# One list of work for all engines, against finer segments and a list for each engine, in a four-layer kernel

## The diff under test

`ORDER` becomes `ORDERS`, a list for each of four engines. Segments are cut finer: a norm into statistics and application, a pair of scans into single ones, the projections into six, an MLP's products into quarters, keys, queries and values of L2 and L3 into segments of their own. The banks are given out in the order of TensorE's list. The statistics of the norms get tiles for each stream. TensorE waits for V ahead of the first product that reads it (step `LAG_PV`, 3) and not ahead of step 0. The segment `y_rk` (`kk` and `rr`) is cut in two, and on ScalarE the tanh table or the gelu table serves the second, none is asked for ahead of the first.

```diff
@@ the lists @@
-ORDER = [
-    "x_turn2", "y_norm", "x_qkv1", "y_turn", *steps_of(1, 0, 1), "y_shift", *steps_of(1, 2, 3), "y_maa",
-    *steps_of(1, 4, 4), "y_x5 0", *steps_of(1, 5, 5), "y_x5 1", *steps_of(1, 6, 6), "y_x5 2", *steps_of(1, 7, 7),
-    "y_proj 0", "y_x5 3", *steps_of(1, 8, 9), "y_x5 4", *steps_of(1, 10, 11), "x_half1", *steps_of(1, 12, 12),
-    "y_proj 1", *steps_of(1, 13, 13), "x_out1", "y_proj 2", "x_kv2", "x_turn3", "y_rep 0", "x_q2", "y_proj 3",
-    *steps_of(2, 0, 1), "y_rep 1", "y_p 0", *steps_of(2, 2, 3), "y_col 0", "y_rep 2", "y_p 1", *steps_of(2, 4, 4),
-    "y_col 1", "y_rep 3", *steps_of(2, 5, 6), "y_p 2", *steps_of(2, 7, 7), "y_bonus", *steps_of(2, 8, 8), "x_half2",
-    "x_out2", "y_p 3", "y_col 2", "y_col 3", "x_turn4", "y_mean", "x_fc", "y_var", "x_proj", "y_gate", "x_kc3",
-    "x_turn5", "y_wo", "x_qkv3", *steps_of(3, 0, 2), "y_turn2", *steps_of(3, 3, 4), "y_mix_k", *steps_of(3, 5, 6),
-    "y_mix_r", *steps_of(3, 7, 11), "x_half3", *steps_of(3, 12, 13), "x_out3", "y_rk", "x_turn6", "y_kv", "x_m1",
-    "x_m2",
-]
+def parts_of(segment, first=0, last=3):
+
+    return [f"{segment} {k}" for k in range(first, last + 1)]
+
+
+
+ORDERS = {
+    "PE": [
+        "x_turn2", "x_qkv1", "y_turn", *steps_of(1, 0, 5), "y_maa", *steps_of(1, 6, 6), "y_x5 0", "y_x5 1",
+        "y_x5 2", *steps_of(1, 7, 8), "y_x5 3", *steps_of(1, 9, 9), "y_proj 0", "y_x5 4", *steps_of(1, 10, 10),
+        "x_half1", *steps_of(1, 11, 13), "y_proj 1", "x_out1", "y_proj 2", "y_proj 3", "y_proj 4", "x_v2 0",
+        "x_k2", "x_v2 1", "x_turn3", "y_rep 0", "x_q2", "y_proj 5", *steps_of(2, 0, 1), "y_rep 1",
+        *steps_of(2, 2, 3), "y_col 0", "y_rep 2", "y_col 1", "y_rep 3", *steps_of(2, 4, 7), "y_bonus",
+        *steps_of(2, 8, 8), "x_half2", "x_out2", "y_col 2", "y_col 3", "x_turn4", "y_mean",
+        *parts_of("x_fc", 0, 3), *parts_of("x_proj", 0, 1), "y_var", *parts_of("x_proj", 2, 3), "x_kc3",
+        "x_turn5", "y_wo", "x_k3", "x_q3", *parts_of("x_v3", 0, 1), *steps_of(3, 0, 2), "y_turn2",
+        *steps_of(3, 3, 12), "x_half3", *steps_of(3, 13, 13), "x_out3", "y_kk", "y_rr", "x_turn6", "y_kv",
+        *parts_of("x_m1", 0, 3), *parts_of("x_m2", 0, 3),
+    ],
+    "ACT": [
+        "x_turn2", "y_norm", "x_qkv1", "y_turn", *steps_of(1, 0, 5), "y_maa", *steps_of(1, 6, 9), "y_proj 0",
+        *steps_of(1, 10, 13), "y_proj 1", "x_out1", "y_proj 2", "y_proj 3", "x_norm1", "y_proj 4", "x_k2",
+        *parts_of("x_v2", 0, 1), "x_turn3", "y_rep 0", "y_proj 5", "x_q2", *steps_of(2, 0, 0), "y_rep 1",
+        *steps_of(2, 1, 2), "y_rep 2", *steps_of(2, 3, 3), "y_rep 3", *steps_of(2, 4, 8), "x_out2", "x_turn4",
+        "y_mean", *parts_of("x_fc", 0, 3), "y_var", "y_gate", "x_turn5", "y_wo", "x_k3", "x_q3",
+        *parts_of("x_v3", 0, 1), *steps_of(3, 0, 2), "y_turn2", *steps_of(3, 3, 13), "x_out3", "y_kk", "y_rr",
+        "x_turn6", *parts_of("x_m1", 0, 3),
+    ],
+    "DVE": [
+        "x_turn2", "y_norm", "y_norm1", *steps_of(1, 0, 4), "y_shift", *steps_of(1, 5, 6), "y_x5 0",
+        *steps_of(1, 7, 7), "y_x5 1", *steps_of(1, 8, 9), "y_x5 2", *steps_of(1, 10, 11), "y_x5 3",
+        *steps_of(1, 12, 13), "y_x5 4", "x_out1", "x_norm1", "x_norm2", "y_rep 0", "y_scan 0", "y_ruk",
+        "y_scan 1", "y_silu", *steps_of(2, 0, 1), "y_rep 1", "y_scan 2", "y_scan 3", *steps_of(2, 2, 3),
+        "y_rep 2", "y_scan 4", "y_scan 5", *steps_of(2, 4, 4), "y_rep 3", *steps_of(2, 5, 8), "y_scan 6",
+        "y_scan 7", "x_out2", "y_bonus", "x_norm3", "y_att", "y_mean", "y_var", "y_gate", "x_proj", "y_wo",
+        "y_norm2", "x_k3", *steps_of(3, 0, 5), "y_turn2", *steps_of(3, 6, 6), "y_mix_k", *steps_of(3, 7, 11),
+        "y_mix_r", *steps_of(3, 12, 13), "x_out3", "x_norm4", "y_kv", "x_m2",
+    ],
+    "POOL": [
+        "x_turn2", "x_qkv1", "y_x5 0", "y_x5 1", "y_x5 2", "y_x5 3", "y_x5 4", "x_k2", "y_p 0", "y_p 1",
+        "y_p 2", "y_p 3", "x_q2", "y_p 4", "y_p 5", "y_p 6", "y_p 7", "x_fc", "x_k3", *steps_of(3, 1, 1),
+        *steps_of(3, 3, 3), "x_out3", "y_kk",
+    ],
+}
 
...
@@ run @@
-        def run(engine, segments, counts=(), fresh=None):
+        def run(engine, order, segments, counts=(), fresh=None):
 
             def tile(x, y):
                 if fresh is not None:
                     fresh()
-                for segment in ORDER:
+                for segment in order:
                     kind, part = (segment.split() + [None])[:2]
                     j = x if kind[0] == "x" else y
-                    if j is not None and kind in segments:
+                    if j is not None:
                         segments[kind](j) if part is None else segments[kind](j, int(part))
...
@@ GpSimd: products of the scans @@
-            def y_p(j, r):
-
+            def y_p(j, n):
+
+                r, k = n // SCANS, n % SCANS
                 c = ROUNDS[r][0]
                 pool.wait_ge(*taken(j, "r"))
-                for k in range(SCANS):
-                    pool.wait_ge(sig["scanned"], nth(j, "scanned", r * SCANS + k + 1))
-                    v = scan[r % 2][:, k * DD:(k + 1) * DD, :, 0:L]
-                    pool.tensor_tensor(v, v, by_seq(rT[:, c])[:, None].to_broadcast([P, DD, NB, L]), ALU.mult)\
-                        .then_inc(sig["p"], 1)
-
-            def y_rk(j):
+                pool.wait_ge(sig["scanned"], nth(j, "scanned", n + 1))
+                v = scan[r % 2][:, k * DD:(k + 1) * DD, :, 0:L]
+                pool.tensor_tensor(v, v, by_seq(rT[:, c])[:, None].to_broadcast([P, DD, NB, L]), ALU.mult)\
+                    .then_inc(sig["p"], 1)
+
+            def y_kk(j):
...
@@ ScalarE @@
             def x_out1(j):
                 inverse_root(j, "x", 1)
+
+            def x_norm1(j):
                 inverse_root(j, "x", 2)
...
+                elif part == 3:
                     whole(j, ("v",), vT[:])
+                elif part == 4:
                     whole(j, ("r",), rT[:])
                 else:
                     table(TANH_EXP)
...
-            def y_rk(j):
-                table(GELU_TANH)
+            def y_kk(j):
                 whole(j, ("kk",), kkT[:], ACT.Relu)
+
+            def y_rr(j):
+                table(TANH_EXP, GELU_TANH)
                 whole(j, ("rr",), rr_tok, ACT.Tanh, src=by_block(bank("rr")[:]), scale=0.5)
 
...
@@ TensorE @@
             def x_att1(j, part):
-                if part == 0:
+                if part == LAG_PV:
                     pe.wait_ge(*taken(j, "v1"))
                 attention(j, 1, part, score1, value1)
...
                     pe.wait_ge(sig["mask_rows"], nth(j, "mask_rows", 1))
+                if part == LAG_PV:
                     for p in range(NP):
                         pe.wait_ge(*taken(j, "v2", p))
...
+            def mlp_product(j, name, w, hidden_of, part):
+
+                if part == 0:
+                    pe.wait_ge(*spare(j, name))
+                p, first = part // 2, part % 2 * MI // 2
+                for m in range(first, first + MI // 2):
+                    if p == 0 and m % MH == 0:
+                        pe.wait_ge(*taken(j, hidden_of, m // MH))
+                    ins = pe.matmul(bank(name)[:, p * E:(p + 1) * E], hT[:, m, p * P:(p + 1) * P], w[:, m],
+                                    start=m == 0, stop=m == MI - 1)
+                if part == 3:
+                    ins.then_inc(fills(name), 1)
+
+            def x_proj(j, part):
+                mlp_product(j, "proj", proj_w, "fc", part)
 
...
             def x_att3(j, part):
                 if part == 0:
                     pe.wait_ge(*taken(j, "q3"))
+                if part == LAG_PV:
                     for p in range(NP):
                         pe.wait_ge(*taken(j, "v3", p))
...
@@ VectorE @@
-                for k in range(SCANS):
-                    dve.wait_ge(*taken(j, "vrep", r, k))
-                    line = scan[r % 2][:, k * DD:(k + 1) * DD].rearrange("p d b t -> p (d b t)")
-                    dve.tensor_tensor_scan(line, decay[:, c].rearrange("p d b t -> p (d b t)"), line, 0.0, ALU.mult, ALU.add)\
-                       .then_inc(sig["scanned"], 1)
-
-            def y_col(j, r):
-                if r == len(ROUNDS) - 1:
-                    dve.wait_ge(*taken(j, "bon"))
-                    dve.wait_ge(*full(j, "att"))
-                    dve.tensor_tensor(attT[:], by_chunk(bank("att")[:]), bonv[:], ALU.add).then_inc(drains("att"), 1)
+
+            def y_scan(j, n):
+                r, k = n // SCANS, n % SCANS
+                c = ROUNDS[r][0]
+                dve.wait_ge(*taken(j, "vrep", r, k))
+                line = scan[r % 2][:, k * DD:(k + 1) * DD].rearrange("p d b t -> p (d b t)")
+                dve.tensor_tensor_scan(line, decay[:, c].rearrange("p d b t -> p (d b t)"), line, 0.0, ALU.mult, ALU.add)\
+                   .then_inc(sig["scanned"], 1)
+
+            def y_att(j):
+                dve.wait_ge(*taken(j, "bon"))
+                dve.wait_ge(*full(j, "att"))
...
             def x_out1(j):
```

(139 more changed lines are left out.)

120 lines of the change are left out of this document (56 added, 64 removed).

## The computation

```python
# L0: a recurrent layer (state of 8x8 for each of 32 heads) and its feed-forward
xn = ln(x); sx = shift(xn) - xn
xxx = tanh((xn + sx * maa_x) @ maa_w1)                    # five mixes: w, k, v, r, g
x5 = xn + sx * (maa_stack + xxx @ maa_w2)
w = exp(-exp(time_decay + tanh(x5_w @ decay_w1) @ decay_w2)); r, k, v = x5_r @ Wr.T, x5_k @ Wk.T, x5_v @ Wv.T
g = silu(x5_g @ Wg.T)
att[t] = r[t] . (u * k[t] v[t] + s);  s = k[t] v[t] + w[t] * s       # the scan
x = x + groupnorm(att) * g @ Wo.T
xn2 = ln(x); x = x + sigmoid(xr @ ffn_Wr.T) * (square(relu(xk @ ffn_Wk.T)) @ ffn_Wv.T)
# L1: grouped attention on ctx (8 key heads), then x = ln(out @ Wo + bo + x)
# L2: ln, attention on ctx (16 heads, mask), residual; ln, gelu MLP (256 -> 1024 -> 256), residual
# L3: queries and residual from x, keys and values from ctx and x; rmsnorm, gelu MLP, residual
```

## Baseline

| | |
|---|---|
| time, median of 3 (lowest, highest) | 2726.96 us (2725.39, 2731.61) |
| the profiled execution's own time | 2712.12 us |
| its span in the trace | 2710.4 us |
| PE busy | 2277.1 us (84%) |
| DVE busy | 1331.5 us (49%) |
| ACT busy | 1190.6 us (44%) |
| POOL busy | 670.8 us (25%) |
| mean granted clock of TensorE | 0.927 of full speed |
| chain that ended last | PE 44%, issue 28%, DVE 18%, ACT 5%, POOL 4% |
| ACT_TABLE_LOAD on ACT | 131, mean 1283 ns |

### Profiler output for the unedited kernel

How to read it: one execution, slowest core, us unless ns; L and a number is a source line. 1 busy time by engine, 2 the same in 40 slices (tenths; PEclk the granted TensorE clock), 3 DMA queues, 4 the chain that set the end, 5 groups by cost and what they waited for, 6 DMA issues and landing times.

```text
span 2710.4 us, 44893 instructions
## 1 busy us (share of the span) xinstructions
PE 2277.1 (84%) x15620; PEld 1562.3 (58%) x15620; DVE 1331.5 (49%) x2611; ACT 1190.6 (44%) x2492; POOL 670.8 (25%) x557
## 2 busy tenths in 40 slices
PE   4688978888888888988888888888888889888877
PEld 3356655565566555655565566655665566556645
DVE  2463454536545464454635545464454644545442
ACT  2344534435444444434444444444444445344343
POOL 3231221313212231231312213132131312213111
PEclk8699999899998989999899998999989899898989
DMA  6000000000000000000000000000000000000000
GB/s 171 13 6 5 17 5 17 1 5 16 5 17 1 15 7 5 17 5 15 3 5 17 5 17 1 13 9 5 17 5 13 5 5 17 5 17 1 3 2 5
DMA packets 82574, 34.76 MB, mean 13 GB/s; under 512 B 61892, under 2 KB 81640, under 8 KB 82408
## 3 DMA queue, kind: packets, MB, share of 16 engines
q1 hardware_dynamic: 80676, 30.85, 4.4%
q10 hardware_dynamic: 1732, 1.27, 0.2%
HBM read 27.91 MB, written 4.19 MB: 12 GB/s over the span
## 4 chain that ended last, share of the span: by engine, by line
PE 44%; issue 28%; DVE 18%; ACT 5%; POOL 4%; DVEq 1%; ACTq 0%; POOLq 0%
PE bank L1054 18%; DVE mx L1665 5%; PE bank L1403 5%; DVE scan L1604 3%; PE bank L1107 3%; PE bank L1279 3%; DVE probs L1669 2%; PE bank L1436 2%; PE bank L1347 2%; DVE scan L1597 2%; PE bank L1205 2%; PE bank L1323 2%; PE bank L1076 2%; POOL b_tok L688 1%; PE bank L1285 1%
## 5 line engine op out<-in xcount | busy, mean ns | idle before, releaser
L920 ACT ACTIVATE probs<-probs 128x512 f32<-128x512 f32 x320 | 201.3, 629 | 396.0 <-DVE probs L1669 396.0
L728 POOL TENSOR_TENSOR arena<-arena,head 128x512 f32<-128x512 f32 (+1 forms) x128 | 172.3, 1372 | 658.6 <-ACT arena L797 386.9
L1205 PE MATMUL bank<-ident,probs 128*128 128x128 f32 x1280 | 237.7, 315 | 84.8 <-ACT probs L920 60.6
L1205 PEld LDWEIGHTS bank<-ident,probs 128*128 128x128 f32 x1280 | 163.7, 158 | 245.6 <-issue 131.5
L1665 DVE TENSOR_REDUCE mx<-bank 128x8 f32<-128x512 f32 (+1 forms) x320 | 218.7, 683 | 169.7 <-PE bank L1323 84.5
L703 POOL TENSOR_TENSOR scan<-scan,rT 128x512 f32<-128x512 f32 x128 | 205.2, 1623 | 220.2 <-DVE scan L1604 220.2
L797 ACT ACTIVATE probsT<-bank 128x512 f32<-128x512 f32 x320 | 188.2, 588 | 156.4 <-PE bank L1205 156.3
L1669 DVE TENSOR_TENSOR probs<-bank,mx 128x512 f32<-128x512 f32 x320 | 221.1, 691 | 25.8
L1656 DVE TENSOR_TENSOR b_tok<-bank,b_tok 128x512 f32<-128x512 f32 x64 | 44.2, 691 | 367.1 <-PE bank L1403 278.5
L776 ACT ACT_TABLE_LOAD x131 | 168.1, 1283 | 14.5 <-issue 12.2
L990 ACT ACTIVATE arena<-bank,vec 128x256 f32<-128x256 f32 x256 | 107.5, 471 | 146.1 <-PE bank L1054 145.9
(11 more groups left out here) (234 smaller groups left out, 4267.0 us busy)
## 6 DMA issues: line engine op xcount, KB each, us to landing
Kaug<-in_mask_Bx1xSxS_ff SPq DMA_DIRECT2D x64, 128.0 KB, 2.5
x_tok<-in_x SPq DMA_DIRECT2D x16, 256.0 KB, 2.7
ctx_tok<-in_ctx SPq DMA_DIRECT2D x16, 256.0 KB, 2.7
out<-b_tok SPq DMA_DIRECT2D x16, 256.0 KB, 2.2
m_w<-in_L_xattn_mlp_w SPq DMA_DIRECT2D x2, 1024.0 KB
fc_w<-in_L_xattn_fc_w SPq DMA_DIRECT2D x1, 1024.0 KB
proj_w<-in_L_xattn_proj_w SPq DMA_DIRECT2D x1, 1024.0 KB
crow<-in_ctx SPq DMA_DIRECT2D x32, 4.0 KB
```

What stands on the lines that cost most here:

```text
L728: pool.tensor_tensor(block_keys(layer, p, c, of_pair), src[:, :, None, :].to_broadcast(shape), head4[:, None, :, None].to_broadcast(shape) ...
L920: act.activation(slot, slot, ACT.Exp).then_inc(sig[f"exp{layer}"], 1)
L1205: ins = pe.transpose(bank("T", layer, n)[:, m * P:(m + 1) * P], probs[n % 3][:, m * P:(m + 1) * P], ident[:])
```

## Expected

The prediction took TensorE to bound the kernel through its short waits. Gains of 4, 2 and 3 us less 3.5 us make 5.5 us for each of 15 passes, some 82 us: 2727 - 82 = 2645 us, range 2585 to 2710 us.

## Timing with the edit

Faster: a run takes 6.0% less time than it did.

The changed kernel takes 2562.47 us (median of 4, 2553.09 to 2566.33) where the kernel before takes 2726.18 us on the same chip. The ratio is 0.9397, with a 95% interval of 0.9361 to 0.9434: it is 6.0% faster, by 164 us. The profiled execution took 2553.09 us, 159 us less than the profiled one of before.

A forecast was written before the change was run, and what follows sets the result against it.

The forecast's parts named there:

- 4 us for L3's attention: L3's attention: VectorE's sx work three steps later removes most of TensorE's 2.14 us wait and the slow stretch behind, about 4 us.
- 2 us for V and the table: Wait for V (0.99 us) moves behind the first scores; without a table load, kk's 1.79 us wait shrinks; together about 2 us.
- 3 us for L1 and L2: L1 and L2: shift later, single scans behind softmax steps, put at 3 us by likeness to L3's attention.
- 3.5 us off for new waits: Waits appearing elsewhere, since a piece put later is read later: 3.5 us set against the gains of a pass.
- TensorE bounds the kernel: Whole kernel: TensorE bounds it through short waits, about 23 us of a 160 us pass, some busy time at low clock.
- The other side: Before L1's and L2's norms: VectorE's mix and scans each lengthen TensorE's wait by 2 us, about 2765 us; slower 0.15.

## Looking back

### Why the prediction was wrong

The main cause: of the 10.5 us that each of 15 passes lost, 5.4 us are in L2's attention, which became shorter (30.1 to 24.7 us) mostly because TensorE's clock no longer falls there. It had 11.2 us of a pass at half clock before and 0.5 us after; the same 192 products kept TensorE busy for 23.8 us before and 19.2 us after, and idle time fell by 0.8 us only. With the lists of that stretch put back on all four engines, and nothing else, the stretch was back at 30.1 us and the kernel 60 +- 16 us slower. The forecast had 5.5 us of a pass and 2645 us; measured were 10.5 us and 2562 us, below the range of 2585 to 2710 us.

The forecast added up 4 us for L3's attention, 2 us for V and the table, and 3 us for L1 and L2, and took 3.5 us off for new waits. The traces have 0.1 us for L3's attention with its wait for V, 1.6 us for the stretch with kk, 8.9 us for L1 and L2, and nothing to take off, since every stretch is counted with its new waits. So the term for L1 and L2 was 5.9 us of a pass too small, the amount taken off 3.5 us too large, and the first two terms together 4.3 us too large. That these errors partly cancel, and the miss is no bigger, is luck. Step by step:

1. *TensorE bounds the kernel, through short waits and the low clock behind them.* Right: its products are the same, and the time fell with its idle time (23.0 to 17.9 us of a pass) and its time at the low clock (20.7 to 15.0 us).
2. *The shift of L0 put three steps later in L3's attention saves the wait of 2.14 us and the slow stretch behind it, 4 us of a pass.* Here the mechanism failed. The wait went, but the shift's difference (sx) and the mix then delayed a later softmax step, a wait of 1.72 us arose, and the clock was low for longer behind it (10.6 us of a pass, before 5.7 us). The stretch took 26.6 us before and 26.5 us after. With VectorE's list of that stretch alone put back the kernel took 2556.4 us, the same within 14 us. The 4 us were not out of reach: in the one pass of 15 in which the clock stayed full behind the new wait, the stretch took 23.0 us.
3. *V later and no table load ahead of kk: 2 us of a pass.* Nearly right in sum. The stretch with kk became 1.6 us shorter, and with the gelu table alone put back ahead of kk the wait returned and the kernel was 20 +- 14 us slower. The wait for V only shrank from 0.99 to 0.70 us: the first scores of L3 are written to the PSUM banks that V's products were written to, so they wait for the same copies, wherever the code waits for V. That follows from the plan of the banks and the trace; it wasn't run.
4. *The same moves in L1 and L2: 3 us of a pass, by likeness.* This is the term of the sum that was furthest off, and the one that carried the time below the range: 3.5 and 5.4 us were measured, 8.9 us in all. In L2 a wait of 3 us for the gate stood ahead of or inside a stretch at half clock in all 15 passes, and with the new lists the clock stayed full in 14 of 15. What was at stake there, 11.2 us of a pass at half clock, was twice what L3's attention had (5.7 us). ScalarE's list alone put back cost 33 +- 15 us, VectorE's alone 22 +- 15 us; TensorE's and GpSimd's were not put back alone. In L1 half of the gain was not a wait: three mixes of L0, which had been spread between attention steps, stand next to each other in TensorE's own list and run at the same time, twelve products in 1.15 us. Made to use the same rows they took 2.85 us and the kernel 27 +- 15 us more.
5. *3.5 us of a pass lost to waits elsewhere.* Too much was taken off. Such waits did arise (1.60 us ahead of L2's scores, 1.72 us in L3, 1.27 us for the last products of the scan), but idle time is net of them 5.0 us of a pass lower.
6. *The other side: longer waits for the normed tokens, to 2765 us.* They did not arise. From L1's last product with Wo to the query of L2 it took 12.0 us before and 12.3 us after, and the stretch of L2's norm 5.9 and 6.0 us.

The effects of the three runs add up to 107 us of 164 us (60 for L2's lists, 27 for the mixes, 20 for the table), if they may be added, which no run shows. The rest was not isolated. By the traces part of it is 1.2 us of a pass less idle time in L1's attention, and part the clock in the other stretches, which changes as soon as one stretch changes.

### What to carry to other kernels

In a kernel whose matmul engine makes short waits all the time, count a wait with the low clock that may follow it: look at the granted clock and the time of a repeated product before and behind the wait, and allow for a move that leaves the same work in the next step to make a new wait with a slow stretch of its own. A list for each engine paid here where one engine's part of a segment can go ahead of the others': the gate's tanh and the state copies on ScalarE sooner (33 +- 15 us, with that engine's list), a bias on GpSimd away from VectorE's scans (seen in the traces, not timed by itself). And products that use few rows of the array belong next to those that use other rows.

### What the hardware showed

Products of 32 rows each, on different rows and next to each other, ran together: twelve in 1.15 us, and 2.85 us when all read the same rows. The Trainium skill, "TensorE: Matmul & The Clock Gate", section "Part 3: Packing small matmuls — row/col tiling", says that small matmuls, each on tiles of 32 rows and columns of its own, run concurrently in the same array; the run agrees.

The granted clock fell behind waits much shorter than the 3.00 us for the gate: behind two of 1.13 and 0.93 us with 1.1 us of work between them (ScalarE's list put back; 0.75 over 27.8 us), and behind one of 1.72 us in L3's attention, while after 1.60 and 1.20 us in L2's attention of the changed kernel it stayed at 1.00 in 14 of 15 passes. The same waits did not always do the same: behind that wait of 1.72 us the clock stayed full in one pass of 15. Idle time alone doesn't tell it either: 3.1 us of idle time went with a clock of 0.75, and 5.7 us with full clock, though slower products also leave less to wait for. What decides between them is left open.

VectorE's scans took 1.23 us by themselves and 3.37 us for two beside GpSimd's residual add of 1.27 us. With VectorE's old list a pair took 3.15 us where that add stood beside it and 2.36 us where the add stood elsewhere. VectorE's two products with r, u and k took 1.77 us beside one of GpSimd's products and 2.64 us beside two. The Trainium skill, "SBUF — State Buffer", section "Who interferes with whom", calls the port pair that both share an exclusive lock; the 1.0 us by which two scans beside the add were longer than a pair elsewhere in the same trace (2.36 us), less than the length of the add, agrees with a scan that stood still for part of it.
